# Four-layer graph kernel on eight cores: the second graph's mask placed behind the first graph's first score rows, and many steps moved one or two places

## The edit

Another order of the same steps.

No step, tile, buffer or instruction is added or taken away. `TABLE` is permuted and `DELAY` gets other numbers. The first lines of the table and the delays, and one of the later stretches:

```diff
 TABLE = """
-ht:0.0 stats:0 ht:0.1 norm:0 w0:0 v0:0.0 mask:0 v0:0.1 v0:0.2 mask:1 v0:0.3 stats:1 s2:0 ht:1.0 ht:1.1 norm:1
-e:0.0 v0:1.0 e:0.1 v0:1.1 v0:1.2 v0:1.3 tr:0.0 tr:0.1 e:0.2 e:0.3 s2:1 pv0:0.0 tr:0.2 e:1.0 pv0:0.1 tr:0.3 e:1.1
+ht:0.0 stats:0 norm:0 ht:0.1 w0:0 v0:0.0 v0:0.1 mask:0 v0:0.2 v0:0.3 stats:1 s2:0 ht:1.0 norm:1 e:0.0 ht:1.1 v0:1.0
+v0:1.1 mask:1 v0:1.2 e:0.1 v0:1.3 e:0.2 tr:0.0 tr:0.1 e:0.3 s2:1 pv0:0.0 tr:0.2 e:1.0 pv0:0.1 e:1.1 tr:0.3 elu:0.0
...
-sc:6.20 pc:5.7 tr:6.15 sc:6.21 tr:6.16 sc:6.22 tr:6.17 tr:6.18 tr:6.19 z2:5 elu:5.0 tr:6.20 sc:6.23 elu:5.1
-pv:6.1 elu2:5.0 elu2:5.1 sc:6.24 tr:6.21 ri:6.0 stats:7 sc:6.25 tr:6.22 tr:6.23 sc:6.26 norm:7 tr:6.24 rb:6.0
+sc:6.18 sc:6.19 pc:5.6 sc:6.20 tr:6.15 pc:5.7 sc:6.21 sc:6.22 tr:6.16 tr:6.17 z2:5 tr:6.18 tr:6.19 elu:5.0 tr:6.20
+elu:5.1 sc:6.23 elu2:5.0 sc:6.24 tr:6.21 elu2:5.1 ri:6.0 stats:7 sc:6.25 pv:6.1 sc:6.26 tr:6.22 tr:6.23 norm:7
...
 DELAY = {
-    "act": {"sc": 4, "e": 4, "v0": 1, "rb": 1, "pc": 1, "ms": 2, "xa": 4, "vp": 2, "qk": 2, "gate": 1, "pv0":
-            1},
-    "dve": {"mask": 5, "xp": 4, "elu2": 1, "bc": 4, "y": 1, "maskt": 5, "qk": 3, "xa": 8, "gate": 5, "cn": 6,
-            "no": 2},
-    "pe": {"pv": 4},
+    "act": {"sc": 4, "e": 2, "v0": 1, "rb": 1, "pc": 1, "ms": 4, "xa": 4, "vp": 2, "qk": 2, "gate": 1, "pv0": 1,
+            "stats": -1, "z2": 1, "y": -3, "ri": -2, "ad": -2, "ga": -1, "w0": 1, "cn": -2, "wa": -1, "maskt": 2},
+    "dve": {"mask": 5, "xp": 4, "elu2": 1, "bc": 3, "y": 1, "maskt": 4, "qk": 3, "xa": 7, "gate": 5, "cn": 6,
+            "no": 2, "v0": -1, "w0": -2, "pv0": 1, "rb": -1, "ms": -2, "cols": 2, "norm": -1, "wa": -2, "ad": -1,
+            "bias": 2, "z2": -1},
+    "pe": {"pv": 4, "mask": 2, "ad": 1, "ri": -1, "z2": -3, "ht": 1, "wa": -2, "e": 1, "cols": -1, "elu2": -3,
+            "cn": 1, "vp": 1, "no": 1, "w0": 1},
 }
```

More of the change, by code:

```diff
@@ L64 @@
 TABLE = """
-ht:0.0 stats:0 ht:0.1 norm:0 w0:0 v0:0.0 mask:0 v0:0.1 v0:0.2 mask:1 v0:0.3 stats:1 s2:0 ht:1.0 ht:1.1 norm:1
-e:0.0 v0:1.0 e:0.1 v0:1.1 v0:1.2 v0:1.3 tr:0.0 tr:0.1 e:0.2 e:0.3 s2:1 pv0:0.0 tr:0.2 e:1.0 pv0:0.1 tr:0.3 e:1.1
-elu:0.0 pv0:0.2 pv0:0.3 e:1.2 tr:1.0 elu2:0.0 elu:0.1 tr:1.1 pv0:1.0 elu2:0.1 stats:2 tr:1.2 pv0:1.1 pv0:1.2
-ht:2.0 ht:2.1 maskt:0.0 ad:0 norm:2 qk:2.0.0 e:1.3 elu:1.0 qk:2.0.1 elu2:1.0 vp:2.0 tr:1.3 pv0:1.3 elu:1.1
-sc:2.0 wa:0 vp:2.1 elu2:1.1 sc:2.1 tr:2.0 stats:3 qk:2.1.0 sc:2.2 sc:2.3 sc:2.4 sc:2.5 tr:2.1 sc:2.6 tr:2.2
@@ new lines @@
+v0:1.1 mask:1 v0:1.2 e:0.1 v0:1.3 e:0.2 tr:0.0 tr:0.1 e:0.3 s2:1 pv0:0.0 tr:0.2 e:1.0 pv0:0.1 e:1.1 tr:0.3 elu:0.0
+pv0:0.2 pv0:0.3 tr:1.0 e:1.2 elu:0.1 elu2:0.0 tr:1.1 elu2:0.1 pv0:1.0 stats:2 tr:1.2 pv0:1.1 pv0:1.2 ht:2.0 ht:2.1
+ad:0 maskt:0.0 norm:2 qk:2.0.0 e:1.3 elu:1.0 qk:2.0.1 elu2:1.0 vp:2.0 tr:1.3 pv0:1.3 wa:0 elu:1.1 sc:2.0 elu2:1.1
+vp:2.1 sc:2.1 tr:2.0 stats:3 qk:2.1.0 sc:2.2 sc:2.3 sc:2.4 sc:2.5 tr:2.1 sc:2.6 tr:2.2 qk:2.1.1 tr:2.3 sc:2.7 tr:2.4
+sc:2.8 tr:2.5 tr:2.6 sc:2.9 sc:2.10 sc:2.11 tr:2.7 pv:2.0 tr:2.8 sc:2.12 norm:3 sc:2.13 tr:2.9 tr:2.10 sc:2.14
@@ new lines @@
+ht:3.0 sc:2.15 tr:2.11 ht:3.1 sc:2.16 sc:2.17 tr:2.12 tr:2.13 sc:2.18 qk:3.0.0 sc:2.19 tr:2.14 tr:2.15 qk:3.0.1
+sc:2.20 tr:2.16 sc:2.21 tr:2.17 sc:2.22 bias:0 pv:2.1 tr:2.18 sc:2.23 tr:2.19 ri:2.0 sc:2.24 tr:2.20 tr:2.21 sc:2.25
+sc:2.26 sc:2.27 tr:2.22 tr:2.23 vp:3.0 sc:2.28 tr:2.24 tr:2.25 rb:2.0 sc:2.29 no:2.0 tr:2.26 tr:2.27 maskt:0.1
+sc:2.30 sc:2.31 pv:2.2 tr:2.28 sc:3.0 tr:2.29 ri:2.1 tr:2.30 sc:3.1 tr:2.31 sc:3.2 pv:2.3 rb:2.1 no:2.1 sc:3.3
+sc:3.4 tr:3.0 sc:3.5 sc:3.6 y:2.0 y:2.1 stats:4 qk:3.1.0 sc:3.7 tr:3.1 tr:3.2 qk:3.1.1 norm:4 tr:3.3 tr:3.4 sc:3.8
@@ new lines @@
+sc:3.9 ht:4.0 ht:4.1 sc:3.10 sc:3.11 tr:3.5 rows:4 tr:3.6 vp:4.0 tr:3.7 tr:3.8 sc:3.12 cols:4 sc:3.13 vp:4.1 sc:3.14
+tr:3.9 xp:4 tr:3.10 xa:4.0 xa:4.1 tr:3.11 xa:4.2 xa:4.3 tr:3.12 vp:3.1 xb:4.0 xb:4.1 sc:3.15 xb:4.2 sc:3.16 pv:3.0
+tr:3.13 xb:4.3 bc:4.0 tr:3.14 bc:4.1 bc:4.2 tr:3.15 tr:3.16 ms:4.0 ms:4.1 ms:4.2 sc:3.17 ms:4.3 sc:3.18 pc:4.0
+sc:3.19 bc:4.3 tr:3.17 pc:4.1 bc:4.4 tr:3.18 sc:3.20 pc:4.2 bc:4.5 pc:4.3 sc:3.21 pc:4.4 sc:3.22 bc:4.6 bc:4.7
+pv:3.1 maskt:1.0 ri:3.0 pc:4.5 pc:4.6 sc:3.23 pc:4.7 sc:3.24 sc:3.25 rb:3.0 no:3.0 tr:3.19 sc:3.26 tr:3.20 tr:3.21
@@ new lines @@
+z2:4 tr:3.22 elu:4.0 elu:4.1 sc:3.27 elu2:4.0 sc:3.28 tr:3.23 elu2:4.1 tr:3.24 sc:3.29 pv:3.2 sc:3.30 tr:3.25
+tr:3.26 stats:6 tr:3.27 sc:3.31 norm:6 tr:3.28 tr:3.29 tr:3.30 ri:3.1 ht:6.0 ht:6.1 tr:3.31 pv:3.3 rb:3.1 qk:6.0.0
+qk:6.0.1 no:3.1 y:3.0 y:3.1 vp:6.0 stats:5 sc:6.0 sc:6.1 vp:6.1 norm:5 sc:6.2 tr:6.0 sc:6.3 sc:6.4 ht:5.0 ht:5.1
+sc:6.5 tr:6.1 sc:6.6 tr:6.2 sc:6.7 rows:5 tr:6.3 tr:6.4 vp:5.0 tr:6.5 sc:6.8 cols:5 sc:6.9 sc:6.10 vp:5.1 tr:6.6
+xp:5 qk:6.1.0 xa:5.0 xa:5.1 tr:6.7 xa:5.2 tr:6.8 xa:5.3 sc:6.11 maskt:1.1 xb:5.0 xb:5.1 pv:6.0 tr:6.9 xb:5.2 sc:6.12
@@ new lines @@
+xb:5.3 tr:6.10 sc:6.13 qk:6.1.1 sc:6.14 bc:5.0 tr:6.11 tr:6.12 bc:5.1 bc:5.2 ms:5.0 ms:5.1 ms:5.2 ms:5.3 pc:5.0
+bc:5.3 pc:5.1 bc:5.4 sc:6.15 pc:5.2 bc:5.5 tr:6.13 sc:6.16 bc:5.6 pc:5.3 pc:5.4 bc:5.7 sc:6.17 pc:5.5 tr:6.14
+sc:6.18 sc:6.19 pc:5.6 sc:6.20 tr:6.15 pc:5.7 sc:6.21 sc:6.22 tr:6.16 tr:6.17 z2:5 tr:6.18 tr:6.19 elu:5.0 tr:6.20
+elu:5.1 sc:6.23 elu2:5.0 sc:6.24 tr:6.21 elu2:5.1 ri:6.0 stats:7 sc:6.25 pv:6.1 sc:6.26 tr:6.22 tr:6.23 norm:7
+rb:6.0 tr:6.24 sc:6.27 tr:6.25 ht:7.0 ht:7.1 sc:6.28 no:6.0 tr:6.26 sc:6.29 sc:6.30 qk:7.0.0 qk:7.0.1 pv:6.2 tr:6.27
@@ new lines @@
+cn:6.0 sc:6.31 tr:6.28 tr:6.29 vp:7.0 vp:7.1 sc:7.0 ri:6.1 sc:7.1 tr:6.30 tr:6.31 qk:7.1.0 sc:7.2 tr:7.0 tr:7.1
+sc:7.3 sc:7.4 sc:7.5 qk:7.1.1 sc:7.6 tr:7.2 tr:7.3 sc:7.7 sc:7.8 sc:7.9 tr:7.4 rb:6.1 pv:6.3 tr:7.5 sc:7.10 no:6.1
+sc:7.11 tr:7.6 sc:7.12 tr:7.7 sc:7.13 sc:7.14 tr:7.8 cn:6.1 pv:7.0 sc:7.15 tr:7.9 sc:7.16 tr:7.10 sc:7.17 tr:7.11
+sc:7.18 ri:7.0 sc:7.19 tr:7.12 tr:7.13 gate:6.0 tr:7.14 sc:7.20 tr:7.15 sc:7.21 tr:7.16 sc:7.22 tr:7.17 sc:7.23
+sc:7.24 tr:7.18 gate:6.1 sc:7.25 sc:7.26 pv:7.1 tr:7.19 tr:7.20 rb:7.0 tr:7.21 no:7.0 tr:7.22 sc:7.27 sc:7.28
@@ L99 @@
+tr:7.23 tr:7.24 sc:7.29 tr:7.25 tr:7.26 sc:7.30 sc:7.31 pv:7.2 cn:7.0 tr:7.27 tr:7.28 ri:7.1 tr:7.29 tr:7.30 pv:7.3
+rb:7.1 tr:7.31 ga:7.0 ga:7.1 no:7.1 cn:7.1 gate:7.0 gate:7.1
 """
```

## The computation

```
h = relu(layernorm(x)); v = h @ w; s1 = v @ a1; s2 = v @ a2              # layer 0, one head
e = leaky_relu(s1 + s2^T, 0.1), masked by adj; x += elu(softmax(e) @ v)
h = relu(layernorm(x)); q, k, v = h @ Wq, h @ Wk, h @ Wv                 # layer 1, 8 heads of 32
x += relu(softmax(q k^T / sqrt(32), masked) @ v) @ Wo
h = relu(layernorm(x)) @ W                                               # layer 2, 8 heads
x += elu(softmax(leaky_relu(s_i + s_j, 0.2), masked) @ h)
h = relu(layernorm(x)); c = attention as in layer 1, other weights       # layer 3
g = sigmoid([c, h] @ Wg^T + bg); x += g * h + (1 - g) * c
```

## Where the time went without the edit

| what | value |
|---|---|
| time, median of 3 | 343.35 us (342.12 to 343.37) |
| span of the profiled execution, slowest core | 341.1 us |
| spans of the eight cores | 335.1 to 341.1 us |
| PE busy | 300.4 us (88%) |
| PEld busy | 227.1 us (67%) |
| DVE busy | 256.2 us (75%) |
| ACT busy | 225.1 us (66%) |
| POOL busy | 76.5 us (22%) |
| mean granted TensorE clock, core 2 | 0.970 |

### Profiler output for the unedited kernel

The page is one execution under the profiler, slowest core; times in us unless marked ns, Lnnn a source line. Parts: engine busy times, 40 slices in busy tenths (PEclk is TensorE's granted clock), DMA queues, the critical chain, the costliest instruction groups (busy, mean ns, idle before and its releaser), DMA issues. The chain is left out here.

```text
span 341.1 us, 7451 instructions; the slowest of 8 cores (335.1 to 341.1 us)
## 1 busy us (share of the span) xinstructions
PE 300.4 (88%) x2652; PEld 227.1 (67%) x2652; DVE 256.2 (75%) x621; ACT 225.1 (66%) x527; POOL 76.5 (22%) x128
## 2 busy tenths in 40 slices
PE   0859988899999998899879889989985999999994
PEld 0737865566686676689665667579854676687773
DVE  3456885599888898988695498998959638968824
ACT  1125734499898688869786077855876749978821
POOL 2010131250000104537831011715854000000000
PEclk9996999999999999999979999999997699999999
DMA  6980000707160073000000440044000062800001
GB/s 125 296 288 1 2 0 20 167 20 167 40 147 1 3 152 97 0 5 2 4 0 2 92 94 0 3 89 100 4 0 0 2 134 55 185 2 31 34 2 61
DMA packets 14954, 20.68 MB, mean 61 GB/s; under 512 B 2371, under 2 KB 7750, under 8 KB 14918
## 3 DMA queue, kind: packets, MB, share of 16 engines
q1 hardware_dynamic: 14918, 20.20, 24.6%
HBM read 6.56 MB, written 1.05 MB: 22 GB/s over the span
## 5 line engine op out<-in xcount | busy, mean ns | idle before, releaser
L796 DVE CUSTOM_DVE_ANT_0 probs<-pscore,mask 128x512 f32<-128x512 f32 x128 | 84.6, 686 | 25.3 <-issue 22.6
L667 ACT ACTIVATE probs<-probs,shift 128x512 f32<-128x512 f32 x128 | 91.5, 718 | 7.9 <-DVE shift L796 7.6
L1038 PE MATMUL ptrans<-ident,probs 128*128 128x128 f32 x544 | 81.9, 282 | 12.2 <-ACT probs_t L676 7.6
L1038 PEld LDWEIGHTS ptrans<-ident,probs 128*128 128x128 f32 x544 | 64.2, 144 | 33.6 <-ACT probs L667 13.9
L1031 PE MATMUL pscore<-stack 96*128 96x512 f32 x128 | 57.9, 494 | 3.2 <-DMA stack<-split 2.9
L676 ACT ACTIVATE probs_t<-ptrans 128x512 f32<-128x512 f32 x82 | 47.6, 593 | 10.8 <-PE ptrans L1038 10.0
L401 DVE COPY probs_t<-ptrans 128x512 f32<-128x512 f32 x46 | 31.0, 685 | 1.7 <-PE ptrans L1038 1.6
L1064 PE MATMUL pout<-probs_t,val 128*32 128x256 f32 x512 | 30.9, 382 | 0.9 <-ACT val L601 0.9
L1031 PEld LDWEIGHTS pscore<-stack 96*128 96x128 f32 x128 | 23.3, 196 | 9.9 <-DMA stack<-split 5.3
L1134 PE MATMUL ptrans<-part,edges 128*128 128x66 bf16 x768 | 25.5, 193 | 0.0
L1134 PEld LDWEIGHTS ptrans<-part,edges 128*128 128x128 bf16 x768 | 24.4, 97 | 1.5 <-issue 1.0
(11 more groups left out here) (136 smaller groups left out, 493.9 us busy)
## 6 DMA issues: line engine op xcount, KB each, us to landing
stack<-split SPq DMA_DIRECT2D x96, 128.0 KB, 2.4
probs_t<-in_adj SPq DMA_DIRECT2D x2, 1024.0 KB, 9.5
x<-in_x SPq DMA_DIRECT2D x8, 128.0 KB, 5.0
result<-hn SPq DMA_DIRECT2D x4, 256.0 KB, 2.1
w_v<-in_wv SPq DMA_DIRECT2D x2, 256.0 KB, 7.5
w_qk<-in_wg SPq DMA_DIRECT2D x1, 512.0 KB, 4.2
ot<-in_w0t SPq DMA_DIRECT2D x1, 256.0 KB, 4.1
w_s<-in_w SPq DMA_DIRECT2D x1, 256.0 KB, 6.1
```

Source lines behind the costliest of these rows:

```text
L667: sc.activation(buf[:, :], buf[:, :], ACT.Exp, scale=-1.0, bias=shift[g][:, step[2]:step[2] + 1], accum_out=sums[g][:, b, t, head:head + 1 ...
L796: vec.tensor_tensor_reduce(out=probs[turn(step, SCORES) % RING][:, :], in0=pscore[turn(step, SCORE_BANKS) % 3][:, :], in1=mask[g][:, t, :] ...
L1038: last = nc.tensor.transpose(dst[:, P * c:P * c + P], src[:, P * c:P * c + P], ident[:, :])
```

## Timing with the edit

The edit saved 1.6% of the run time.

The kernel with the new order takes 337.37 us, median of 4 runs (336.75 to 338.73), beside 343.36 us for the kernel before on the same chip (342.12 to 343.76, 4 runs). By these medians it is 6.0 us faster. The ratio over the runs is 0.9838, 95% interval 0.9809 to 0.9866, or 1.6%. The ratios leave out executions in which a die ran slow at a lower clock, while the medians of two sets further down include one each (354.36 and 374.38 us), which shifts them by under 0.3 us.

The account below looks back on a forecast made before the run. TensorE was taken to bound the kernel over most of the span; 343.35 us less 3.5 us from layer 0, with the other swaps at zero, gave 339.9 us, say 340.0 us, range 335.5 to 344.0 us.

Parts of the forecast that it names:

- the front: Layer 0: normalisation ahead of the second graph's mask removes TensorE's 3.34 us idle; 3.5 us carried to the end.
- the clock as a part inside it: Granted clock of 0.77 between 20 and 35 us would partly recover, inside the same 4.2 us.
- the 4.2 us: Layer 0: second graph's first score tile at about 30.2 us instead of 34.42 us, at most 4.2 us earlier.
- Everything else counted as zero: Rest of the permutation, neighbours moved a place or two where TensorE is nearly full: zero, give or take 3 us.
- The way to the other side: A later swap starves TensorE again, costing about 5 us: 345.5 us; chance 0.17 for slower by over 0.5%.

## Review

### Why the time came within the range, and which steps failed

**Main cause.** The new order is 6.0 us faster (337.37 us beside 343.36 us) mainly because TensorE no longer runs at half clock where it has no time to spare. There are two such places, and one move accounts for each. With only the second graph's mask moved behind the first graph's third score tile on VectorE (the first graph's mask then falls behind the second graph's statistics), the kernel took 339.18 us beside 343.02 us, 3.8 us faster. With only one output product of layer 3 (pv:6.1, 32 matmuls of the first graph) moved behind three transposes and two score tiles on TensorE, it took 341.03 us beside 343.00 us, 2.0 us faster. All other swaps together showed nothing clear of noise: layer 0 wholly new gave 339.06 us, and everything behind layer 0 wholly new gave 341.50 us. Added up, 1.8 us at the front and 2.0 us late, about four of the six microseconds are the clock; this is an estimate from the figures below.

**The front: right step, right size, but the clock weighed too little.** The prediction said that VectorE's wait for the adjacency holds TensorE 3.34 us, that the move frees it, that the second graph's scores start at most 4.2 us earlier, and it carried 3.5 us. The wait is gone, the scores start 2.5 us earlier, the first normalisation of layer 1 ends 3.3 us earlier in the median of the cores, and the part alone gave 3.8 to 4.0 us. But the prediction took this for time won by the order, with the clock as a part inside it. The larger part is the clock. From the first graph's first score tile to the end of that normalisation, cores that ran the old order at full clock took 23.96 us, those at half clock for 3.4 us took 25.65 us, and those at half clock for 6.8 us took 26.80 us; the new order takes 24.26 us at full clock. In the mean of the cores the half clock cost 1.8 us, and the order itself, by the wait that is gone, saves about 1.0 us; on the slowest core, which sets the time, both come to more (that normalisation ended at 51.18 us before, and at 47.08 us with the masks moved alone). The half clock came right after TensorE's wait, on 32 of 40 cores with the old order and on none of 24 with the new. The trace row from which the 4.2 us came, the second graph's first score tile at 34.42 us, was of a core that had lost time to both; on cores of the old order at full clock this tile started at 30.6 to 31.8 us, and in the new order at 31.1 us in the median.

**Everything else counted as zero: this step failed.** The prediction took the rest of the permutation for swaps without net effect, give or take 3 us. It gave 1.5 us by itself (ratio 0.9966, 0.9942 to 0.9989), and the new order in the late stretch of layer 3 alone (about 235 to 270 us) gave 1.9 us. The cause is again the clock. Before, the output product ran ahead of TensorE's waits for the transposed probabilities; the clock fell behind it and stayed at half for 2.0 to 4.6 us into the part where TensorE hardly waits, from the last graph's normalisation to its first score tile, which took 14.59 to 15.83 us. In the new order the wait comes first and the product fills the rest of it, partly at half clock. The clock is full again when that normalisation ends, and the part behind it takes 13.65 us on every core. With the other swaps of the stretch kept and the product put back, the half clock reached into that part again (14.60 to 15.87 us) and no gain was left that stands clear of noise (342.60 us beside 343.00 us, ratio 0.9984, 0.9962 to 1.0005).

The Trainium skill, in "TensorE: Matmul & The Clock Gate", section "HAM oscillation — how this bites in real kernels", describes a matmul kernel that waits between its tiles and then runs throttled, and puts the loss at half of the throttled time. Here 0.46 us were lost for each us at half clock where TensorE was full, which agrees. Where it was waiting anyway, the loss was nil: with the late stretch new, the time from score tile 6.21 to the last graph's first score tile was 29.53 us on the core without half clock, and 29.52 to 29.56 us on six cores with 3.4 or 6.8 us of it.

**The way to the other side.** The prediction priced one stretch of 10 us at a clock of 0.52 at about 5 us, should a swap create one, and came to 345.5 us. The swaps took such a stretch off the path instead, and it had cost 0.9 to 2.2 us (14.59 to 15.83 us beside 13.65 us), not 5. The 10 us also hold time ahead of the normalisation, in which TensorE waits for VectorE and ScalarE and a half clock costs nothing.

**The sum.** 340.0 us was forecast and 337.37 us measured, inside 335.5 to 344.0 us: a gain of 3.35 us forecast, 6.0 us measured. The missing 2.6 us are mostly the late stretch. That the time still lies inside the range is owed to the 3 us either way that were left for the swaps; their effect was not foreseen.

**Open.** The two halves of the change multiply to 0.9907 x 0.9966 = 0.987, and the whole measured 0.9838; with intervals of 0.002 to 0.003 on each, the last 1 us is not told from noise. The two single moves add up to 5.8 us by the medians, but no run had them both without the rest. That the wait makes the clock fall rests on the order in time and on the two moves that took the fall away or shifted it; no run set the clock by itself.

### What to carry to other kernels

Look at the granted clock core by core before pricing an idle gap of TensorE: the slow stretch behind it can cost more than the gap. When cores of one execution are compared for this, compare them from a point where they are still equal, as a core that fell may also have started late. Where a wait can't be removed, try to place it early and fill its end with work that is ready, so that the clock has recovered before the part in which TensorE hardly waits; here that was worth 2.0 us with one step moved. Since the slowest of eight cores sets the time, a slow stretch that most cores meet costs nearly its full size.

### What was not expected of the hardware

Cores with the same program and starts within about a microsecond differed in whether the clock fell near 24 us and for how long (not at all on 8 of 40, 3.4 us on 12, 6.8 us on 20). Two cores of one execution whose second mask started 0.2 us apart took 23.96 and 26.90 us for the same stretch behind it. The longest falls went with late adjacency: in the median the second graph's mask started 10.3 us after the first normalisation's end on cores that did not fall, 10.6 us on those with 3.4 us and 11.5 us on those with 6.8 us. A product at half clock took 3.56 us instead of 1.93 us and the kernel still became faster by 2.0 us.
